# Attention projection stage: norm and operand placement moved between engines, narrower Newton, scan read from PSUM

**Trace summary.** One profiled execution on the slowest core, in us unless ns is written; L12 is line 12 of the kernel. 1 busy time (PEld: TensorE's weight loads), 2 busy tenths in 40 slices (PEclk: granted clock), 3 DMA queues, 4 the chain that ended last, 5 costly groups with the idle time before them and its releaser, 6 DMA issues.

```text
span 728.5 us, 14169 instructions
## 1 busy us (share of the span) xinstructions
PE 557.2 (76%) x3796; PEld 361.2 (50%) x3797; DVE 444.2 (61%) x1338; ACT 283.2 (39%) x757; POOL 356.2 (49%) x563
## 2 busy tenths in 40 slices
PE   2776406999999999798769998159878696589990
PEld 2333102455555454444448888035545565388880
DVE  7888883666867767766544554464657573445542
ACT  1555412344444434442334555034424213345550
POOL 7345452566655766775443556212224165635550
PEclk9988755899999999999998999567979776879995
DMA  8999100000000000000012221400000001122226
GB/s 290 383 378 378 44 0 0 1 1 2 1 1 1 8 9 9 12 12 15 30 32 72 72 80 58 122 1 1 2 0 2 1 30 36 51 67 80 73 66 180
DMA packets 40358, 47.43 MB, mean 65 GB/s; under 512 B 4464, under 2 KB 27632, under 8 KB 40048
## 3 DMA queue, kind: packets, MB, share of 16 engines
q1 hardware_dynamic: 35696, 37.30, 15.8%
q0 software_dynamic: 4608, 9.48, 3.9%
HBM read 16.16 MB, written 30.60 MB: 64 GB/s over the span
## 4 chain that ended last, share of the span: by engine, by line
PE 51%; DVE 22%; issue 6%; ACT 6%; POOL 5%; DVEq 3%; DMA 3%; POOLq 2%; SPq 1%; ACTq 0%
PE bank L1221 12%; PE bank L798 10%; PE bank L1229 5%; PE bank L787 4%; ACT probs L874 4%; PE bank L810 2%; POOL slot_rows L462 2%; PE bank L1583 2%; POOLq L910 2%; POOL probs L906 2%; PE bank L820 2%; PE bank L1213 2%; PE bank L1056 2%; PE bank L1567 1%; DMA qks<-results 1%
## 5 line engine op out<-in xcount | busy, mean ns | idle before, releaser
L874 ACT ACTIVATE probs<-bank 128x512 f32<-128x512 f32 (+1 forms) x192 | 87.0, 528 | 140.0 <-PE bank L787 138.2
L1142 POOL DMA_INDIRECT results<-big,homes x80 | 76.4, 955 | 78.0 <-ACT big L1284 77.4
L906 POOL TENSOR_SCALAR_AFFINE_SELECT probs<-probs 128x128 f32<-128x128 f32 (+1 forms) x192 | 60.7, 341 | 73.5 <-ACT probs L874 73.2
L1221 PE MATMUL bank<-big,probs 128*128 128x128 f32 x640 | 95.3, 295 | 1.3
L798 PE MATMUL bank<-probs,big 128*64 128x256 f32 (+3 forms) x512 | 86.5, 461 | 11.7 <-POOL probs L906 11.6
L1221 PEld LDWEIGHTS bank<-big,probs 128*128 128x128 f32 x640 | 82.6, 202 | 10.1 <-issue 5.4
L911 POOL TENSOR_TENSOR first_two<-probs 128x384 f32<-128x384 f32 x64 | 64.2, 1003 | 18.3 <-issue 14.1
L1276 ACT ACTIVATE big<-bank 128x256 f32<-128x256 f32 x80 | 30.7, 384 | 71.0 <-PE bank L1221 70.9
L1303 DVE COPY homes<-big 128x1 int32 (+1 forms) x80 | 12.3, 154 | 72.1 <-PE bank L1213 72.1
L1518 POOL TENSOR_SCALAR_AFFINE_SELECT big<-big 128x512 f32<-128x512 f32 x32 | 20.0, 651 | 72.8 <-ACT big L1694 72.7
L798 PEld LDWEIGHTS bank<-probs,big 128*64 128x64 f32 x512 | 32.1, 140 | 47.3 <-issue 25.8
(11 more groups left out here) (241 smaller groups left out, 1113.6 us busy)
## 6 DMA issues: line engine op xcount, KB each, us to landing
slot_rows<-blank SPq DMA_DIRECT2D x2, 9804.0 KB, 53.4
big<-slot_rows SPq DMA_DIRECT2D x80, 64.5 KB
qks<-results SPq DMA_DIRECT2D x16, 256.0 KB, 4.9
wff<-in_ffn_in SPq DMA_DIRECT2D x1, 2304.0 KB, 13.0
results<-big,homes POOLq DMA_INDIRECT x80
wfo<-in_ffn_out SPq DMA_DIRECT2D x1, 1152.0 KB, 12.9
x<-in_x_in SPq DMA_DIRECT2D x4, 256.0 KB, 3.7
out<-x SPq DMA_DIRECT2D x4, 256.0 KB, 2.7
```

The costliest lines, as they stand in the source:

```text
L874: se.activation(probs[:, g, 512 * c:512 * c + WIDTH[c]], SB[c][:, 0:WIDTH[c]], ACT.Exp).then_inc(S["expd"], 1)
L906: last = ge.affine_select(out=blk, in_=blk, compare_op=ALU.is_ge, fill=0.0, base=0, pattern=[[0, n], [1, P]] if n > 1 else [[1, P]], chann ...
L1142: nc.gpsimd.indirect_dma_start(yg[f][:, :], bass.IndirectOffsetOnAxis(homes[:, j:j + 1], 0), ys[:, j % NB, :], None).then_inc(stored_y[j % ...
L1221: last = te.matmul(MID[k][:, c * P:(c + 1) * P], wst[:, k, c * P:(c + 1) * P], xT[:, k, :], start=True, stop=True)
```

**Starting point.**

| what | us |
|---|---|
| time, median of 3 (lowest, highest) | 726.62 (726.43, 727.39) |
| the profiled execution's own time | 730.25 |
| its span | 728.5 |
| first norm reduction (L692) of the four batches starts at | 23.0, 41.2, 62.4, 84.8 |
| keys' dots of the third batch ready (start of tanh) | 69.5 |
| split of keys and of queries, third batch | 70.6 to 75.3, 75.4 to 78.5 |
| last batch: scan starts, last maximum placed | 110.2, 114.5 |
| attention's first transpose | 114.6 |
| busy from 60 to 80: VectorE, ScalarE, GpSimd, TensorE | 17.60, 9.50, 11.53, 11.09 |

**Computes.**

```python
x = x + attn_a(layernorm(x), W_q, W_k, W_v, W_nudge, chamber_bonus, W_out, simple_roots)
x = x + ffn(layernorm(x), ...)
x = x + attn_b(layernorm(x), ...)      # retention
x = x + ffn(layernorm(x), ...)
...
# attn_a, x is (4, 512, 128), 16 heads of 4 query/key and 64 value columns
Q = normalize((x @ W_q.T).reshape(b, t, 16, 4))
K = normalize((x @ W_k.T).reshape(b, t, 16, 4))
V = (x @ W_v.T).reshape(b, t, 16, 64)
Qn = normalize(einsum('bthd,hde->bthe', Q, W_nudge))
k_dots = einsum('bthd,rd->bthr', K, simple_roots)
s = sigmoid(3.0 * k_dots)
k_bonus = einsum('bthc,hc->bth', cw, chamber_bonus)   # cw: products of s and 1 - s over 4 bits
scores = einsum('bqhd,bkhd->bhqk', Qn, K) / 2 + k_bonus, causal, softmax, times V, times W_out
```

**Change tried.**

- The Newton iteration runs on 128 columns (key norm; the larger of the bounded query product and the folded norm) and no longer on 192.
- Keys and queries, which lie side by side, are split by one set of five instructions on 512 columns. ScalarE places the six query copies as well as the six key copies, and does so for batch b-1 between the two halves of the values of batch b.
- ScalarE applies the layer norm (scale and shift) in place of VectorE.
- The scan reads the bank in PSUM; the copy ahead of it is gone.
- The layer norm's inverse deviations are taken by GpSimd's power in place of Newton, here and in the retention stage. GpSimd clears the key operand (`ks`) after the first of these powers, and ScalarE waits for that clearing ahead of its first scaling.
- The loops over batches are unrolled.

```diff
-            inverse_deviations(slice(tiles[0], tiles[-1] + 1))
...
+            ve.tensor_scalar(nv[:, own], mv[:, own, 1], EPS, None, ALU.add).then_inc(S["ln_var"], 1)
+            ve.wait_ge(S["ln_dev"], nth + 1)
+
+        def power_pool(pool, tiles, nth):
+
+            own = slice(tiles[0], tiles[-1] + 1)
+            pool.wait_ge(S["ln_var"], nth + 1)
+            nc.gpsimd.tensor_tensor(lninv[:, own], nv[:, own], halves[:, own], ALU.pow).then_inc(S["ln_dev"], 1)
...
             act.wait_ge(S["k_cleared"], 1)
...
+            scale_x(0)
+            copy_x(0)
+            copies(0)
+            scale_x(1)
+            values(0, 0)
+            values(0, 1)
+            copy_x(1)
+            tanh(0)
+            for b in range(1, B):
                 copies(b)
                 values(b, 0)
+                place_parts(b - 1)
+                if b < B - 1:
+                    scale_x(b + 1)
                 values(b, 1)
-                if not final:
+                if b < B - 1:
                     copy_x(b + 1)
                 tanh(b)
...
+            place_parts(B - 1)
...
+            power_pool(pool, range(TT), 0)
+            ge.memset(ks.rearrange("p s n -> p (s n)"), 0.0)
+            pool.drain()
+            ge.memset(ks.rearrange("p s (q n) -> p (s q) n", n=SLOT)[:, :, 27:30], 1.0)
+            pool.drain().then_inc(S["k_cleared"], 1)
+            power_pool(pool, range(TT, NT), 1)
...
+                ve.scalar_tensor_tensor(nv[:, J:2 * J], nq, NORM2, nu, ALU.mult, ALU.max)
+                ve.tensor_scalar(nv[:, 0:J], nk, NORM2, None, ALU.max)
+                ve.drain()
+                ve.tensor_scalar(nv[:, J:2 * J], nv[:, J:2 * J], TINY, None, ALU.max)
...
                 dve.wait_ge(S["k_placed"], b + 1)
-                split(ve, kv, kpart, res)
+                split(ve, oflat[:, 0:2 * J * DK], parts, res)
                 dve.sem_inc(S["k_parts"], 1)
-                split(ve, qv, qpart, res)
-                place(ve, qs, b, (0, 4, 8), qpart[:, 0, :], DK)
-                place(ve, qs, b, (12, 16), qpart[:, 1, :], DK)
-                place(ve, qs, b, (20,), qpart[:, 2, :], DK)
-                ve.drain()
...
-                ve.tensor_copy(bT[0:H, :], bank[5][0:H, :])
-                ve.drain()
-                ve.tensor_tensor_scan(mT[0:H, :], bT[0:H, :], bT[0:H, :], LOW, ALU.max, ALU.max)\
+                ve.tensor_tensor_scan(mT[0:H, :], ones[0:H, 0:1].to_broadcast([H, T]), bank[5][0:H, :], LOW, ALU.mult, ALU.max)\
...
+            power_pool(pool, range(TT), 2)
             select(0, 0)
+            power_pool(pool, range(TT, NT), 3)
```

More of the change, by code:

```diff
@@ L112, in hybrid_block_kernel @@
         lninv = sb("lninv", [P, NT])
-        nv = sb("nv", [P, 3 * J])
-        ny = sb("ny", [P, 3 * J])
-        nt = sb("nt", [P, 3 * J])
+        nv = sb("nv", [P, 2 * J])
+        ny = sb("ny", [P, TT + 1])
+        nt = sb("nt", [P, 2 * J])
+        shift = sb("shift", [P, NT])
         xn = sb("xn", [P, TT, D])
@@ L142, in hybrid_block_kernel @@
         n2 = take(3 * J)
-        rqk = take(3 * J)
-        fu = take(J)
+        rqk = take(2 * J)
         dots = take(J * DK)
@@ L149, in hybrid_block_kernel @@
         mneg = take(J)
-        bT = take(T)
         mT = take(T)
-        res = take(J * DK)
+        res = take(2 * J * DK)
         bonres = take(J)
@@ L161, in hybrid_block_kernel @@
         bdf = sb("bdf", [P, J, 8])
-        qpart = sb("qpart", [P, 3, J * DK], BF16)
-        kpart = sb("kpart", [P, 3, J * DK], BF16)
+        parts = sb("parts", [P, 3, 2 * J * DK], BF16)
         mpart = sb("mpart", [P, 3, J], BF16)
@@ L173, in hybrid_block_kernel @@
             x_loaded x_rest loads loads_v loads_late consts_ready zero_set finished stored phase seen
-            fold_ready proj_ready xn_ready xn_turned xnT_ready qk_done qk_out qk_used v_done v_out
+            fold_ready proj_ready ln_var ln_dev ln_ready xn_ready xn_turned xnT_ready qk_done qk_out qk_used v_done v_out
             dots_ready tanh_ready sig_used bonus_ready bonus_turned max_ready max_turned max_used
@@ L216, in rsqrt, with layernorm_stats @@
                 ve.drain()
-        def layernorm_stats(tiles):
+        def layernorm_stats(tiles, nth):
             tiles = list(tiles)
@@ L226, in layernorm_stats @@
             ve.drain()
-            inverse_deviations(slice(tiles[0], tiles[-1] + 1))
-        def inverse_deviations(own):
-            ve.tensor_scalar(nv[:, own], mv[:, own, 1], EPS, None, ALU.add)
-            ve.drain()
-            rsqrt(nv[:, own], lninv[:, own], nt[:, own])
+            own = slice(tiles[0], tiles[-1] + 1)
+            ve.tensor_scalar(nv[:, own], mv[:, own, 1], EPS, None, ALU.add).then_inc(S["ln_var"], 1)
+            ve.wait_ge(S["ln_dev"], nth + 1)
+        def power_pool(pool, tiles, nth):
+            own = slice(tiles[0], tiles[-1] + 1)
+            pool.wait_ge(S["ln_var"], nth + 1)
+            nc.gpsimd.tensor_tensor(lninv[:, own], nv[:, own], halves[:, own], ALU.pow).then_inc(S["ln_dev"], 1)
         def normalise(b, outs, at=None):
@@ L473, in project @@
                 pe.wait_ge(S["xn_ready"], b + 1)
-                pe.sem_inc(S["seen"], 1)
                 for t in range(TT):
@@ L483, in project @@
                 last.then_inc(S["qk_done"], 1)
-                if isinstance(b, int) and b == 0:
+                if b == 0:
                     pe.wait_ge(S["loads_v"], 2 * 16)
@@ L519, in proj_pe @@
             turn_bonus(0)
-            with pe.Fori(1, B - 1) as b:
+            for b in range(1, B - 1):
                 project(b + 1)
@@ L544, in copy_x, with scale_x @@
                 se.activation(xnT[:, :], bank[0][:, :], ACT.Copy).then_inc(S["xnT_ready"], 1)
+            def scale_x(b):
+                act.wait_ge(S["xn_turned"], b + 1)
+                act.wait_ge(S["ln_ready"], min(b, 1) + 1)
+                for t in range(TT):
+                    j = b * TT + t
+                    last = se.activation(xn[:, t, :], x[:, j, :], ACT.Identity, bias=shift[:, j:j + 1],
+                                         scale=lninv[:, j:j + 1])
+                last.then_inc(S["xn_ready"], 1)
             def copies(b):
@@ L568, in proj_act, with place_parts @@
             act.wait_ge(S["k_cleared"], 1)
-            def batch(b, final=False):
+            def place_parts(b):
+                act.wait_ge(S["k_parts"], b + 1)
+                for dst, own, where in ((qs, 0, ((0, 4, 8), (12, 16), (20,))),
+                                        (ks, J * DK, ((0, 12, 20), (4, 16), (8,)))):
+                    d = dst[:, b * NG:(b + 1) * NG, :].rearrange("p g (q s) -> p (g q) s", s=SLOT)
+                    for i, slots_ in enumerate(where):
+                        for c in slots_:
+                            last = se.activation(d[:, :, c:c + DK], parts[:, i, own:own + J * DK]
+                                                 .rearrange("p (j w) -> p j w", w=DK), ACT.Copy)
+                last.then_inc(S["k_placed"], 1)
+            scale_x(0)
[7 more added lines that the diff above has]
+            for b in range(1, B):
                 copies(b)
                 values(b, 0)
+                place_parts(b - 1)
+                if b < B - 1:
+                    scale_x(b + 1)
                 values(b, 1)
-                if not final:
+                if b < B - 1:
                     copy_x(b + 1)
                 tanh(b)
[L576 to L587, removed]
+            place_parts(B - 1)
         def split(e, v, parts, left):
@@ L611, in proj_pool @@
             ge = nc.gpsimd
[L612 to L616, removed]
             ge.memset(ones[:, :], 1.0)
-            ge.memset(blank[:, :, :].rearrange("p c w -> p (c w)"), 0.0)
-            ge.memset(counts[:, 0, :], 0.0)
             ge.memset(halves[:, :], -0.5)
@@ L624, in proj_pool @@
             ge.memset(halves[:, 0:1], -0.5)
+            pool.drain()
+            power_pool(pool, range(TT), 0)
+            ge.memset(ks.rearrange("p s n -> p (s n)"), 0.0)
+            pool.drain()
+            ge.memset(ks.rearrange("p s (q n) -> p (s q) n", n=SLOT)[:, :, 27:30], 1.0)
+            pool.drain().then_inc(S["k_cleared"], 1)
+            power_pool(pool, range(TT, NT), 1)
+            ge.memset(blank[:, :, :].rearrange("p c w -> p (c w)"), 0.0)
+            ge.memset(counts[:, 0, :], 0.0)
             pool.wait_ge(S["x_loaded"], 2 * 16)
@@ L638, in proj_pool @@
             pool.drain()
-            with pool.Fori(0, B) as b:
+            for b in range(B):
                 pool.wait_ge(S["tanh_ready"], b + 1)
-                pool.sem_inc(S["seen"], 1)
                 ge.tensor_scalar(sig, sig, 0.5, 0.5, ALU.mult, ALU.add)
@@ L671, in proj_dve, with shifts @@
             ve.tensor_copy(identb[:, :], ident).then_inc(S["consts_ready"], 1)
-            layernorm_stats(range(TT))
+            def shifts(own, nth):
+                layernorm_stats(range(own.start, own.stop), nth)
```

(49 more changed lines are left out.)

**After the run.** Run time went down by 1.0%.

| | before | after |
|---|---|---|
| time, median of 4 (lowest, highest) | 726.52 us (724.63, 727.39) | 718.30 us (717.62, 718.78) |
| ratio of after to before, 95% interval | | 0.9897 (0.9868 to 0.9926), 5.4 to 9.6 us less |
| span of the profiled execution | 728.5 | 716.1 |
| attention's first transpose | 114.64 | 104.05 |
| first norm reduction of the four batches | 23.0, 41.2, 62.4, 84.8 | 25.65, 38.85, 58.10, 76.72 |

The two spans differ by 12.4 us and the medians by 8.2. The profiled execution of before was a long one: it took 730.25 us where the median is 726.52, its span was 728.5, and in twelve other executions of the same kernel, read without their traces, the span lay between 721.7 and 727.4. The stage of the change did not vary: a second trace of the old projection stage, in the first experiment, has attention at 114.14.

The account below looks back on a forecast made before the run. VectorE was taken to bound the kernel up to 114.6 us, with ScalarE setting the pace after the change. 726.6 less 7 (projection stage) less 4 (retention stage) gave about 715.5 us, range 706 to 721.

Parts of the forecast that it names:

- the limit after the change: Projection stage: ScalarE expected to set the pace of batches three and four, where VectorE alone could go at about 17.5 us.
- the order of the batches: Projection stage: first batch starts at 24.7 us, then 40.2, 59.7 and 79.2, with attention at about 107.7.
- ScalarE would set the pace, at 19.5 us a batch: Projection stage, batches three and four: ScalarE's copies, values, placement, norm, tanh and waits for TensorE fill some 19.5 us.
- splitting once saves 1 us a batch: Projection stage, VectorE: one split of keys and queries in place of two takes off perhaps 1 us a batch.
- the narrower Newton saves 0.7 us a batch: Projection stage, VectorE: Newton on fewer columns takes off about 0.7 us a batch.
- moving placement and norm to ScalarE frees VectorE: Projection stage: VectorE loses about 1.3 us of query placement and 1.2 us of norm from each batch.
- the start loses 1.7 us to the clearing: Start: the 6.92 us clearing holds ScalarE's first norm until about 15.7, so the first batch starts about 1.7 us later.
- the retention stage gains 4 us: Retention stage: powers replace Newton twice in the chain, leaving about 2 us each, 4 us gained.

Follow-up runs that it names:

- the first experiment: The kernel before, with only the retention stage's inverse deviations taken by GpSimd's power in place of Newton; 721.47 us, ratio 0.9955 to before.

**Why the prediction was right, and which terms were off.**

The prediction was 715.5 us (706 to 721); measured were 718.3. The direction, the limit after the change and the order of the batches held; several terms of its sum were mis-sized, and that the sum came so close is partly luck: the projection stage gained 10.6 us and not 7, the stretches in the retention stage 2.1 and not 4, and the two errors have opposite signs.

Main cause of the outcome: the projection stage ended 10.6 us earlier (attention's first transpose at 104.05 us, before at 114.64), since VectorE, which had set its pace, lost 30 us of work there (busy 95.75 us before, 65.70 after; splitting keys and queries lost 16.5, the query placement 5.2, the norm 4.7, the copy ahead of the scan 2.7). It stopped at 10.6 because ScalarE took over: of the 18.6 us from the third norm reduction to the fourth ScalarE worked 13.0 and waited 5.6 for TensorE, and VectorE waited for ScalarE's copies ahead of every norm reduction, 14.7 us in all (5.8 of them ahead of the first batch, where ScalarE was held by GpSimd's clearing). Two runs show the two halves. The old kernel with nothing but the single split took 718.2 us beside 725.7, with attention at 107.5: relieving VectorE is what pays. The changed kernel with the norms of three batches back on VectorE had attention at 99.35: with ScalarE relieved of 1.64 us a batch, the stage shrinks by a further 4.7 us although VectorE gets more to do.

- That ScalarE would set the pace, at 19.5 us a batch: right, 18.6 were measured. Attention was predicted at 107.7 and came at 104.05, because the first period (from one norm reduction to the next) was 13.2 us and not 15.5, the next two 19.3 and 18.6 and not 19.5, and the last batch needed 27.3 us to attention and not 28.5; a start 0.95 us later than predicted took a part of that back.
- That splitting once saves 1 us a batch: this step was mis-sized. The split fell from 28.4 us to 11.9 over four batches, 4.1 a batch. The prediction had no term for what runs beside the split. In the old kernel ScalarE's tanh comes right after the dots, so GpSimd computes the key bonus while VectorE splits. With the change the tanh comes after both halves of the values (72.4 in the third batch, when the split has ended at 69.9), and the bonus runs beside Newton instead. Two splits in the changed kernel took 17.2 us, one split in the old kernel 17.6: of the 16.5 us saved, about 11 come with either step and the rest with the other. In the changed kernel the single split itself bought little, as ScalarE sets the pace there: with two splits attention came only 1.2 us later.
- That the narrower Newton saves 0.7 us a batch: this holds only where GpSimd is idle. In the first batch its instructions took 3.1 us on 128 columns and 3.8 before on 192. In the other three the bonus now runs beside them, and over the four batches they took 15.9 us, before 14.9. With GpSimd idle throughout, four batches would have taken 12.3 us (an estimate, four times the first batch), so about 3.6 us of what the split gained by losing the bonus came back here.
- That moving placement and norm to ScalarE frees VectorE: true, and the two together were worth nothing here. With the query placement and three norms back on VectorE attention came at 103.13, 0.9 us earlier than with the change. The two moves cancel: with the three norms alone back it came at 99.35, so moving the norm lost 4.7 us, and moving the query placement gained 3.8. The Trainium skill, Perfetto Trace Analysis, "Optimizing Scalar/DVE Operations", says that moving work to ScalarE may make sense where VectorE is saturated. The trace of before had that saturation, 17.60 of 20 us; the placement's 3.8 us agree, and the norm's 4.7 show where the advice ends: at the point where ScalarE becomes the one waited for.
- That the start loses 1.7 us to the clearing: a little more, 2.65. The first norm reduction came at 25.65 (predicted 24.7, before 23.0). With ScalarE's wait for the clearing moved to its first placement it came at 19.88, and attention at 99.11, 4.9 us earlier, so the order of GpSimd's start gave back about a third of what the stage could have gained.
- That the retention stage gains 4 us: mis-sized. The stretches from the variance to its first user became 1.6 and 0.5 us shorter, 2.1 together, because a power of 12 columns took 2.27 us and of 4 columns 1.02; I had assumed the same saving for both. The old kernel with these powers alone ran 3.3 us faster, with an interval from 1.1 to 5.5, too wide to size it better. And the whole stage took 184.2 us after and 184.7 before, so the gain is not seen in full at its end.
- The earlier end of the projection stage and the shorter stretches sum to 12.7 us, and 8.2 were timed. Part is the profiled execution of before, a long one (730.25 us, the median 726.52). The rest stands within what the later stages vary by (last section); which part of them it was is not shown.

How the bonus slows the split is seen in one batch of the old kernel, the second, where the split starts before the bonus (timeline of before):

```profile
50.09 0.43 DVE L594 TENSOR_TENSOR probs<-o,kpart 128x256 f32<-128x256 f32 x1
...
50.93 1.16 POOL L645 TENSOR_TENSOR ot<-bdf,probs 128x512 f32<-128x512 f32 x1
...
51.00 1.36 DVE L598 TENSOR_TENSOR probs<-probs,kpart 128x256 f32<-128x256 f32 x1
```

Both are subtractions of 256 columns with two operands in SBUF. The first started while GpSimd was idle (its next instruction came at 50.32) and took 0.43 us. The second started 0.07 us after a GpSimd instruction of 1.16 us and ended 0.27 us after it: it waited. The changed kernel shows the same on Newton, which now stands under the bonus (timeline after, first and third batch):

```profile
28.38 0.29 DVE L209 TENSOR_TENSOR nt<-probs 128x128 f32<-128x128 f32 x1 [0.50 <-issue]
...
60.79 0.51 POOL L671 TENSOR_TENSOR ot<-ot,probs 128x128 f32<-128x128 f32 x1
60.80 0.64 DVE L209 TENSOR_TENSOR nt<-probs 128x128 f32<-128x128 f32 x1
```

The same multiplication takes 0.64 us beside GpSimd and 0.29 in the first batch, while GpSimd was idle. The Trainium skill, SBUF — State Buffer, "Who interferes with whom", says that a VectorE instruction with two SBUF inputs contends with a GpSimd instruction that reads SBUF, and that this is an exclusive lock and no sharing of bandwidth; these rows agree. That the late tanh is what took the bonus off the split is read from the times of the tanh in the traces; a run that moves the tanh alone was not made. The changed kernel with norms and query placement back on VectorE points the same way: there the split starts 0.7 us after the tanh in three batches, and the single split took 19.9 us and not 11.9.

**What to carry to other kernels.**

Price an instruction by what runs beside it: here a two-operand VectorE instruction cost two to three times its time alone while GpSimd worked in SBUF, and an order of work in which GpSimd's bonus comes after the split took as much off two splits (11.2 us) as making them one did in the old kernel (10.8), though Newton, which it then ran beside, paid a part of that back. When a saturated engine is relieved on several sides at once, find the next engine's period first, for all that goes beyond it is lost: here the single split alone gave 7.5 us and the whole change 8.2, and the norm, moved onto the engine that then set the pace, cost the stage 4.7. And judge a change of this size by the end of its own stage, since stages that no edit touched differed between kernels by up to 8.4 us, as much as the whole change was timed at.

**What was not expected of the hardware.**

The instructions after attention's first transpose are the same in all eight kernels, but for Newton or powers in the retention stage. Their times are not (stage lengths in us in the profiled execution of each):

| | attention | first expert stage | retention | second expert stage |
|---|---|---|---|---|
| before | 276.6 | 71.5 | 184.7 | 81.0 |
| the change | 275.7 | 71.5 | 184.2 | 80.6 |
| before, with the powers in retention | 274.5 | 71.7 | 183.6 | 79.4 |
| the change, three norms on VectorE | 271.4 | 71.6 | 179.2 | 80.2 |
| the change, norms and query placement on VectorE | 279.8 | 71.7 | 180.6 | 81.0 |
| the change, clearing waited for later | 277.8 | 71.3 | 182.2 | 81.1 |
| before, with one split | 276.7 | 71.4 | 182.2 | 80.6 |
| the change, with two splits | 274.7 | 71.5 | 178.5 | 80.7 |

An expert stage begins here at its first scatter of results and the retention stage at its first statistics. The first expert stage repeats within 0.4 us; attention spreads over 8.4 us and retention over 6.2. The longest and the shortest attention, by the windows of the kernel with norms and query placement on VectorE and of the one with three norms there (busy us of TensorE, its weight load, VectorE, ScalarE and GpSimd with counts, then TensorE's granted clock as a share of full speed, DMA share, GB/s):

```profile
103.13:382.92 279.79, 251.26 (x1631) 138.57 (x1632) 177.45 (x454) 109.61 (x263) 160.10 (x292) 0.92 0.04 11
```

```profile
99.35:370.72 271.37, 243.18 (x1631) 135.12 (x1632) 177.10 (x454) 109.78 (x263) 159.99 (x292) 0.96 0.04 11
```

Counts are the same, VectorE, ScalarE and GpSimd are equally busy to within 0.4 us, and TensorE is busy 8.1 us longer at a mean clock of 0.92 than at 0.96. So the difference goes with the granted clock. Over the eight kernels the four shorter attentions had a mean clock of 0.94 to 0.96 and the four longer ones of 0.92 to 0.94; in the retention stage the relation is looser (180.6 us at 0.76, 182.2 at 0.80). Why one kernel is granted more of it in a stage that it shares with the others was not settled; the eight starts of attention differ in time and in how busy TensorE was before, and no run here separated these.

Two smaller things. A cast of 128 x 128 to bf16 on VectorE took 2.69 us in the old kernel, while GpSimd cleared the key operand, and 0.23 after, when that clearing came later. The same page of the Trainium skill (SBUF — State Buffer, "Who interferes with whom") names casts among the instructions that can hold the ports shared with GpSimd; the two durations agree. And clearing 8192 bf16 columns on GpSimd took 6.92 us, where VectorE cleared as many bytes, written as 4096 words of 32 bits, in 3.47.
